# Second attention of a two-layer kernel: bf16 parts from the projection, row maxima split in PSUM, denominators one tile earlier, GpSimd adds in halves

## Chip, cores, metric

One NeuronCore of a Trainium2 (trn2) chip runs the whole program. The metric is the device time of one execution in microseconds (us). The kernel before took 5778.03 us (median of three runs, 5774.61 to 5786.84).

## What is computed

Two transformer layers on 4096 tokens (2 x 2048) of width 256. Only the second layer's attention, and the projection that feeds it, are changed:

```python
qk = x @ W_qk                      # x: layer-normed, 2 x 2048 x 256
q, k = jnp.split(qk, 2, axis=-1)   # 8 heads of 64
v = x @ W_v                        # 8 heads of 32
dots = einsum('bhid,bhjd->bhij', q, k) * 64 ** -0.5
bias = conv[:, clip(j - i, -10, 10) + 10]       # per head
attn = softmax(dots + bias, axis=-1)
out = einsum('bhij,bhjd->bhid', attn, v) @ W_out + b_out
```

The softmax subtracts a row maximum. The kernel computes it in a first pass over all keys, ahead of the pass that makes the probabilities.

## The kernel before, in words

`build` (L2238) runs ten stages, each ended by a barrier of all engines. The change touches two of them.

`project_qkv1` (L1427) takes eight chunks of 512 tokens. For each it makes eight pieces m of Q (m < 4) and K on TensorE (L1516), four PSUM banks in turn; ScalarE copies each piece out (L1487), SyncE stores it to QA1 or KA1 (L1468); then V (L1522), copied by VectorE (L1500). TensorE takes a bank again when the copy of four pieces ago is done.

`relative_attention` (L1534) has 16 steps s: one batch, four heads (two pairs p), 512 queries. Four steps in a row share their keys. A step has 16 tiles J of 128 keys. Two things run interleaved in it:

- the **main pass** of step s. Per tile: `scores` for each pair p (L1804 float32 Q.K, then L1809 a small bf16 product that adds far bias and minus the row maximum from tile `qx`) into `t_ps`; near the diagonal VectorE's `band` (L1890) adds the bias; ScalarE takes exp into one of three buffers `probs` (L1754); `product` with V (L1820) accumulates in `pv_ps`; GpSimd adds the tile to `total` (L1703), 15 adds a step;
- the **maxima** of the next step, in 32 units of two heads x 128 queries x 512 keys: `max_unit` on TensorE is six bf16 products (L1788) of high and middle parts `qs` and `ks` into the one buffer `max_ps`; VectorE reduces it (L1911, or L1902 with the diagonal's bias). Two units per tile, `LAG = 4` tiles ahead, so the last one of step s+1 is at tile 11 of step s. The first 32 + 8 units run before the first tile.

Every engine follows an order written out by hand. TensorE's loop for tile J:

```python
scores(J + 1, 0); late units; scores(J + 1, 1)
max_unit(first); product(J); max_unit(second)
```

so the exp of tile J + 1 runs around the product of tile J. Beside this:

- at tile 11 TensorE's `turn_maxima` (L1794) waits for VectorE's `maxima` (L1914: two adds of the far bias, L1917, a reduce, and four operations that split the maximum into three bf16 parts), turns the 48 columns into rows in `max_ps`; ScalarE copies them (L1728, after its exps of tile 12) and issues two DMAs into `qx` (L1735), which `scores` of the next step's tile 0 waits for;
- at tile 1 of the next step `sums` (L1832) multiplies `total` by ones into `max_ps`, ScalarE copies it (L1724), VectorE takes reciprocals at tiles 2 to 5 (L1940) and the output at tile 6 (L1947);
- parts `qs`: ScalarE's `q_parts` (L1711) and VectorE's `q_rest` (L1880) at tiles 9 and 10; `ks` once per four steps, `k_parts` (L1718) and `k_rest` (L1884) at tiles 5, 6, 14, 15 of steps with s % 4 == 2;
- SyncE's queue holds all other loads, in an order of its own, and the store of the output (L1641).

## Time and profile before

| | us |
|---|---|
| median of three runs | 5778.03 |
| the profiled execution, its own time | 5785.29 |
| its span, first to last instruction | 5783.7 |
| `project_qkv1` in it | 3754 to 3910 |
| `relative_attention`, units before the first tile | 4116 to 4260 |
| `relative_attention`, the 16 steps | 4260 to 5740 |
| mean granted TensorE clock | 0.824 of 2.4 GHz |

All times in the rows are microseconds from the span's start. A timeline row has start, busy time, engine, line, operation, output <- input, shapes, count, and in brackets the idle time of the engine before it with what ended it. PE is TensorE, DVE VectorE, ACT ScalarE, POOL GpSimd, SP SyncE; a trailing q is an engine's sequencer.

### The profile page before, as it was taken

What the parts mean: (1) busy time and instruction counts of PE and PEld (TensorE: products, weight loads), DVE (VectorE), ACT (ScalarE), POOL (GpSimd) and SP (SyncE); (2) the same over time, 40 slices, a digit from 0 to 9 for tenths busy, and PEclk for the clock granted to TensorE, in tenths of its full rate; (3) what the DMA queues carried; (4) which work ended last, traced back from release to release, by engine and by line L of the source; (5) the groups of instructions that cost most, each with busy time, mean ns of one, the idle gap of its engine ahead of it and who ended that gap; (6) DMA issues with size and microseconds to landing.
All of it is one profiled execution on the core that took longest, in us unless ns stands there. A gap on an engine that the chain in (4) does not pass through costs nothing. (4 is left out here: it accounts for less than half of the span.)

```text
span 5783.7 us, 62936 instructions
## 1 busy us (share of the span) xinstructions
PE 4084.8 (71%) x20549; PEld 1785.7 (31%) x20549; DVE 3279.1 (57%) x7342; ACT 2235.0 (39%) x2944; POOL 2118.5 (37%) x1079
## 2 busy tenths in 40 slices
PE   4325777838677367768677778498578788888886
PEld 2213454625455311112121112352122232222223
DVE  4314696918769456768566677302255655655551
ACT  1015354444526125536544637222123333333332
POOL 0020101110110424435433436101037677777685
PEclk9666799967989657769767878798779999999998
DMA  4630202121120423131123320142300010000002
GB/s 171 222 126 32 84 31 88 62 100 42 62 99 20 161 73 102 38 97 31 41 75 87 86 71 10 68 173 89 104 1 10 8 33 10 30 10 8 10 5 93
DMA packets 222113, 385.34 MB, mean 67 GB/s; under 512 B 36032, under 2 KB 160444, under 8 KB 210672
## 3 DMA queue, kind: packets, MB, share of 16 engines
q1 hardware_dynamic: 194560, 245.48, 13.9%
q0 software_dynamic: 24752, 135.43, 6.5%
q8 instruction: 164, 2.69, 0.2%
q14 instruction: 141, 1.16, 0.1%
q10 hardware_dynamic: 2496, 0.59, 0.0%
HBM read 239.07 MB, written 141.77 MB: 66 GB/s over the span
## 5 line engine op out<-in xcount | busy, mean ns | idle before, releaser
L1703 POOL TENSOR_TENSOR a_total<-a_total,a_probs 128x2048 f32<-128x2048 f32 x224 | 1016.5, 4538 | 299.0 <-ACT a_probs L1754 290.8
L1079 POOL TENSOR_TENSOR a_probs<-a_probs,a_FFT 128x1024 f32<-128x1024 f32 (+1 forms) x320 | 653.5, 2043 | 932.1 <-ACT a_probs L1144 931.3
L1278 DVE CUSTOM_DVE_ANT_0 a_trash<-a_max_ps,a_FF 128x512 f32<-128x512 f32 (+3 forms) x1280 | 732.6, 607 | 209.6 <-PE a_max_ps L1183 180.3
L1754 ACT ACTIVATE a_probs<-a_t_ps 128x1024 f32<-128x1024 f32 x512 | 513.8, 1024 | 729.4 <-PE a_t_ps L1809 403.6
L1183 PE MATMUL a_max_ps<-a_kg,a_qg 96*128 96x512 bf16 (+3 forms) x1280 | 522.8, 447 | 297.2 <-DVE a_part_max L1278 180.9
L1911 DVE TENSOR_REDUCE a_part_max<-a_max_ps 128x2 f32<-128x1024 f32 x384 | 470.5, 1225 | 365.3 <-PE a_max_ps L1788 363.6
L1788 PE MATMUL a_max_ps<-a_ks,a_qs 64*128 64x512 bf16 x3072 | 453.1, 404 | 205.6 <-DVE a_part_max L1911 127.7
L814 PE MATMUL e_count_ps<-s_FFT,ident_bf 128*128 128x256 bf16 (+1 forms) x2976 | 431.4, 297 | 230.5 <-DVE s_FFT L883 230.5
L1804 PE MATMUL a_t_ps<-a_qg,a_kg 64*128 64x512 f32 x2048 | 566.8, 633 | 32.8 <-ACT a_probs L1754 32.8
L1163 ACT ACTIVATE a_probs<-a_probs 128x2048 f32<-128x2048 f32 (+1 forms) x320 | 527.9, 1651 | 26.8 <-ACT a_nmT L1136 22.7
L1204 PE MATMUL a_t_ps<-a_qg,a_kg 99*128 99x512 bf16 (+3 forms) x1280 | 412.6, 425 | 113.8 <-DMA a_qg<-a_nmT 100.1
L1325 DVE TENSOR_TENSOR a_probs<-a_t_ps,a_FFT 128x1024 f32<-128x1024 f32 (+1 forms) x320 | 339.6, 1061 | 262.4 <-PE a_t_ps L1204 262.2
L1144 ACT ACTIVATE a_probs<-a_t_ps 128x1024 f32<-128x1024 f32 (+1 forms) x320 | 287.0, 897 | 348.3 <-PE a_t_ps L1204 348.3
L616 POOL COPY e_row_now<-e_row_index 128x1 uint32<-128x1 uint32 x26 | 20.8, 800 | 1044.0 <-PE e_y_ps L803 1044.0
L814 PEld LDWEIGHTS e_count_ps<-s_FFT,ident_bf 128*128 128x128 bf16 x2976 | 278.0, 106 | 387.7 <-DVE s_FFT L883 302.5
L1217 PE MATMUL a_pv_ps<-a_probs,a_vg 128*32 128x512 f32 (+3 forms) x2560 | 332.8, 596 | 45.5 <-ACT a_probs L1163 45.3
L1183 PEld LDWEIGHTS a_max_ps<-a_kg,a_qg 96*128 96x128 bf16 x1280 | 129.0, 103 | 725.0 <-DVE a_part_max L1278 590.2
L718 ACT ACTIVATE s_FFT<-s_upper,s_act_cand 128x512 bf16<-128x512 int16 (+3 forms) x248 | 337.7, 1362 | 8.1
L1788 PEld LDWEIGHTS a_max_ps<-a_ks,a_qs 64*128 64x128 bf16 x3072 | 132.9, 98 | 636.0 <-DVE a_part_max L1911 317.7
L788 PE MATMUL e_h_ps<-e_xsT,e_w 128*128 128x256 f32 x768 | 224.0, 422 | 117.2 <-ACT e_xsT L703 117.2
L883 DVE TENSOR_SCALAR s_FFT<-s_upper,s_cand 128x640 bf16<-128x640 int16 (+2 forms) x558 | 291.5, 552 | 13.0
L1820 PE MATMUL a_pv_ps<-a_probs,a_vg 128*32 128x512 f32 x2048 | 273.4, 606 | 2.2 <-ACT a_probs L1754 2.2
(289 smaller groups left out, 5331.8 us busy)
## 6 DMA issues: line engine op xcount, KB each, us to landing
a_qg<-QS SPq DMA_DIRECT2D x32, 384.0 KB, 9.6
a_kg<-KS SPq DMA_DIRECT2D x8, 1536.0 KB, 9.4
a_vg<-V SPq DMA_DIRECT2D x12, 1024.0 KB, 13.9
a_kg<-KS SPq DMA_DIRECT2D x8, 1152.0 KB, 10.9
XT<-l_ln_xt SPq DMA_DIRECT2D x16, 512.0 KB, 2.6
p_xt<-XT POOLq DMA_DIRECT2D x16, 512.0 KB, 4.2
V<-p_v SPq DMA_DIRECT2D x8, 1024.0 KB, 6.3
QA<-p_full SPq DMA_DIRECT2D x32, 256.0 KB, 3.8
```

The costliest lines, as they stand in the source:

```text
L814: m = pe.matmul(count_ps[:, t, 0:w], c.ident_bf[:], marks[t][:, lo:lo + w], start=(lo == 0), stop=(lo + w == n_keys))
L1079: pool.tensor_tensor(out, out, FFT[:, J:J + 1, c0:CHUNK].broadcast_to([P, 2, CHUNK - c0]), ALU.subtract).then_inc(t_added[1], 1)
L1163: act.activation(probs[:, buffer(s, J), :, c0:CHUNK], probs[:, buffer(s, J), :, c0:CHUNK], ACT.Exp).then_inc(exp_done, 1)
L1183: pe.matmul(max_ps[:, k % 2, 0:w], qg[0:ROWS, u, h, t * P:(t + 1) * P], kg[0:ROWS, u, h, ch * CHUNK:ch * CHUNK + w], start=True, stop=True ...
L1204: m = pe.matmul(t_ps[:, h, c0:CHUNK], kg[0:KR, u, h, J * P:(J + 1) * P], qg[0:KR, u, h, c0:CHUNK], start=True, stop=True)
L1278: dve.tensor_tensor_reduce(trash[:, k % 2, 0:w], max_ps[:, k % 2, 0:w], FF[:, t, ch * CHUNK:ch * CHUNK + w], 1.0, -BIG, ALU.subtract, ALU.max,
L1325: dve.tensor_tensor(probs[:, buffer(s, J), 0:2, c0:CHUNK], t_ps[:, 0:2, c0:CHUNK], FFT[:, J:J + 1, c0:CHUNK].broadcast_to([P, 2, CHUNK - c ...
L1703: pool.tensor_tensor(total[:, s % 2], before, probs[:, n % 3], ALU.add).then_inc(added, 1)
L1754: act.activation(probs[:, n % 3, hs, :], t_ps[:, hs, :], ACT.Exp).then_inc(exp_done, 1)
L1788: m = pe.matmul(max_ps[:, odd, :], qs[rows, s % 2, qp, p, queries], ks[rows, kp, p, keys], start=(qp == 0 and kp == 0), stop=(qp == 1))
L1804: pe.matmul(t_ps[:, 2 * p + odd, :], kg[rows, w % 2, p, J * P:(J + 1) * P], qg[rows, s % NQ, p, :], start=True, stop=False)
L1911: dve.tensor_reduce(part_max[:, p, :, t, ch], max_ps[:], AX.X, ALU.max).then_inc(max_done, 1)
```

## The change

- **Projection.** ScalarE first writes each piece as bf16 (`parts[:, m, 0]`), then the float32 copy; VectorE subtracts the one from the PSUM value for the middle part (64 `scalar_tensor_tensor`); SyncE stores both parts to QS1 or KS1, 64 further DMAs of 256 KB. A bank is free again when VectorE is done.
- **Parts.** `q_parts`, `q_rest`, `k_parts`, `k_rest` go; SyncE loads `qs` and `ks` from QS1 and KS1. In the queue they stand ahead of the float32 keys and queries.
- **First units.** The first 32 + 10 units rotate over three buffers (`max_ps` and both halves of `t_ps`). `turn_maxima(0)` stands after unit 1 of step 1.
- **Maxima.** `LAG` is 5, so the last unit is at tile 10. The far bias is added by ScalarE at its tile 12 (`far_maxima`, 4 or 8 small operations); VectorE makes only the negated maximum (tile 12); TensorE turns it as float32 at tile 13, into `pv_ps`; ScalarE takes the high part after its exps of tile 13 and the middle part after those of tile 14; VectorE's two subtractions stand at its tiles 13 and 14. SyncE issues three DMAs into `qx`, each when its part is ready.
- **Denominators.** `sums` moves from tile 1 to tile 0; the last tile's probabilities go to it directly (a second set of four products), so GpSimd adds 14 tiles. The second unit of tile 0 moves on to the next tiles.
- **GpSimd** adds each tile in two halves, one per pair of heads, and ScalarE's wait for a buffer is per half.

```diff
+                        sp.wait_ge(mid_ready, ch * 8 + m + 1 + 1)
+                        sp.dma_start((QS1 if m < 4 else KS1)[bass.ds(b * 2 + m % 4 // 2, 1), :, :, m % 2, bass.ds(t0, CHUNK)].rearrange("a p c t -> (a p) c t"),
+                                     parts[:, m]).then_inc(full_stored[m], 16)
...
+                    act.activation(parts[:, m, 0], proj_ps[:, m % 4, :], ACT.Copy, scale=SCALE if m < 4 else 1.0).then_inc(high_ready, 1)
...
+                        dve.wait_ge(full_ready, ch * 8 + m + 1 + 1)
+                        dve.scalar_tensor_tensor(parts[:, m, 1], proj_ps[:, m % 4, :], SCALE if m < 4 else 1.0, parts[:, m, 0],
+                                                 ALU.mult, ALU.subtract).then_inc(mid_ready, 1)
...
-                            pe.wait_ge(full_ready, ch * 8 + m - 3 + 1)
+                            pe.wait_ge(mid_ready, ch * 8 + m - 3 + 1)
...
-    LAG = 4
+    LAG = 5
...
+        turned_ps = lambda s: pv_ps[0:4 * GH, s % 2, 0:P]
+        rest_ps = lambda s: pv_ps[0:4 * GH, s % 2, P:2 * P]
...
+        unit_ps = lambda s, k, early: (max_ps[:], t_ps[:, 0:2], t_ps[:, 2:4])[(s * NU + k) % 3 if early else 0]
...
+            def load_ks(w, p):
+                if w:
+                    sp.wait_ge(max_done, (4 * w - 1) * NU + (p + 1) * NU // NP)
+                sp.dma_start(ks[:, :, p, :], KS1[w, :, :, p, :]).then_inc(ks_loaded[p], 16)
+            def load_qs(s):
+                if s > 1:
+                    sp.wait_ge(max_done, (s - 1) * NU)
+                sp.dma_start(qs[:, s % 2], QS1[s // 4, :, :, :, (s % 4) * CHUNK:(s % 4 + 1) * CHUNK]).then_inc(qs_loaded[s % 2], 16)
+            def load_rows(s):
+                if s == 0:
+                    sp.wait_ge(hot_set, 4)
+                if s > 1:
+                    sp.wait_ge(t_ready, (s - 1) * 2 * NT)
+                for part, split in enumerate((nm_high, nm_mid, nm_low)):
+                    sp.wait_ge(split, s + 1)
+                    sp.dma_start(qx[ONE + part:64 + ONE + part + 1:64, s % 2].rearrange("o p (t k) -> o (p t) k", k=P),
+                                 nmT[:, part, :]).then_inc(rows_loaded, 16)
+            load_ks(0, 0)
+            load_qs(0)
...
+            load_ks(0, 1)
+            load_qs(1)
...
+            load_rows(0)
             for s in range(NSTEP):
+                renewed = s % 4 == 2 and s // 4 + 1 < NB * NG
+                if s + 2 < NSTEP and not renewed:
+                    load_qs(s + 2)
...
+                    load_ks(s // 4 + 1, 0)
+                    load_qs(s + 2)
...
+                if renewed:
+                    load_ks(s // 4 + 1, 1)
+                if s + 1 < NSTEP:
+                    load_rows(s + 1)
...
-                for J in range(1, NT):
+                for J in range(1, NT - 1):
...
-                        pool.wait_ge(added, sums_of(s, J - 1))
-                    before = probs[:, (n - 1) % 3] if J == 1 else total[:, s % 2]
-                    pool.tensor_tensor(total[:, s % 2], before, probs[:, n % 3], ALU.add).then_inc(added, 1)
+                    for p in range(NP):
...
+                        pool.wait_ge(exp_done, n * 2 + p + 1)
+                        if J > 1:
+                            pool.wait_ge(added, added_by(s, J - 1, p))
+                        before = probs[:, (n - 1) % 3, hs] if J == 1 else total[:, s % 2, hs]
+                        pool.tensor_tensor(total[:, s % 2, hs], before, probs[:, n % 3, hs], ALU.add).then_inc(added, 1)
...
-                act.activation(qs[:, s % 2, 0], qg[:, s % NQ], ACT.Copy).then_inc(q_high, 1)
...
-                act.activation(ks[:, 0, p], kg[:, w % 2, p], ACT.Copy).then_inc(k_high, 1)
...
-            def maxima_rows(s):
+            def far_maxima(s):
+                act.wait_ge(max_done, (s + 1) * NU)
+                for p in range(NP):
+                    for odd in range(2):
+                        h = group(s) * GH + 2 * p + odd
+                        for keys, rel in far_sides(s):
+                            m = act.activation(part_max[:, s % 2, odd, p, :, keys], part_max[:, s % 2, odd, p, :, keys], ACT.Identity,
+                                               bias=cb[:, h, rel:rel + 1])
+                m.then_inc(far_added, 1)
...
                 act.wait_ge(nm_turned, s + 1)
-                act.activation(nmT[:], max_ps[0:48, 0, 0:P], ACT.Copy).then_inc(nm_copied, 1)
...
-                    act.dma_start(qx[64 * odd + ONE:64 * odd + ONE + 3, s % 2].rearrange("c p (t k) -> c (p t) k", k=P),
-                                  nmT[24 * odd:24 * odd + 24, :]).then_inc(rows_loaded, 16)
...
+                if s > 0:
+                    act.wait_ge(rows_loaded, s * 48)
+                act.activation(nmT[:, 0, :], turned_ps(s), ACT.Copy).then_inc(nm_high, 1)
+            def mid_maxima(s):
+                act.wait_ge(nm_rest, s + 1)
+                act.activation(nmT[:, 1, :], rest_ps(s), ACT.Copy).then_inc(nm_mid, 1)
...
-                    if n >= 3:
-                        act.wait_ge(added, sums_of((n - 3) // NT, (n - 3) % NT))
...
+                        if n >= 3 and (n - 3) % NT < NT - 1:
+                            act.wait_ge(added, added_by((n - 3) // NT, (n - 3) % NT, p))
...
-                    if J == SUMS_AT and s > 0:
+                    if J == 1 and s > 0:
                         copy_sums(s - 1)
-                    if s % 4 == 2 and s // 4 + 1 < NB * NG:
-                        if J == 5:
-                            k_parts(s // 4 + 1, 0)
-                        if J == NT - 2:
-                            k_parts(s // 4 + 1, 1)
-                    if J == LAST_UNIT - 2 and s + 2 < NSTEP:
-                        q_parts(s + 2)
-                    if J == LAST_UNIT + 1 and s + 1 < NSTEP:
-                        maxima_rows(s + 1)
+                    if s + 1 < NSTEP:
+                        if J == LAST_UNIT + 2:
+                            far_maxima(s + 1)
+                        if J == LAST_UNIT + 3:
+                            high_maxima(s + 1)
+                        if J == LAST_UNIT + 4:
+                            mid_maxima(s + 1)
...
+                if early:
+                    if s * NU + k >= 3:
+                        pe.wait_ge(max_done, s * NU + k - 2)
+                else:
                     pe.wait_ge(max_done, s * NU + k)
-                if k == 0 and s > 1:
-                    pe.wait_ge(nm_copied, s)
-                if k == 2 * (LAG + SUMS_AT) + 1 and s > 1:
+                if k == 2 * LAG + 1 and s > 1:
                     pe.wait_ge(sums_copied, s - 1)
...
-                pe.matmul(max_ps[0:48, 0, 0:P], nm_parts[:].rearrange("p a c b t -> p (a c b t)"), c.ident_bf[:], start=True, stop=True).then_inc(nm_turned, 1)
+                pe.wait_ge(neg_ready, s + 1)
+                if s > 1:
+                    pe.wait_ge(y_done, s - 1)
+                pe.transpose(turned_ps(s), neg_max[:].rearrange("q o p t -> q (o p t)"), c.ident[:]).then_inc(nm_turned, 1)
...
-                pe.wait_ge(added, sums_of(s, NT - 1))
...
+                pe.wait_ge(added, added_by(s, NT - 2, NP - 1))
...
-                for h in range(GH):
-                    m = pe.matmul(max_ps[32 * h:32 * h + 32, 0, :], c.ones[:, 0:32], total[:, s % 2, h, :], start=True, stop=True,
-                                  tile_position=(0, 32 * h))
+                for last in range(2):
+                    for h in range(GH):
+                        m = pe.matmul(max_ps[32 * h:32 * h + 32, 0, :], c.ones[:, 0:32],
+                                      probs[:, (s * NT + NT - 1) % 3, h, :] if last else total[:, s % 2, h, :],
+                                      start=(last == 0), stop=(last == 1), tile_position=(0, 32 * h))
                 m.then_inc(sums_ready, 1)
...
-                max_unit(0, k)
-            turn_maxima(0)
-            pe.wait_ge(nm_copied, 1)
+                max_unit(0, k, early=True)
...
-                max_unit(1, k)
+                max_unit(1, k, early=True)
+                if k == 1:
+                    turn_maxima(0)
+            pe.wait_ge(max_done, NU + 2 * LAG)
...
-                        for u in late:
-                            max_unit(*u)
-                        late = []
+                        if J > 1:
+                            for u in late:
+                                max_unit(*u)
+                            late = []
                         scores(*following, 1)
+                    more, late = late + more, []
                     if more:
                         max_unit(*more[0])
                     product(s, J)
-                    if J == SUMS_AT and s > 0:
+                    if J == 0 and s > 0:
                         sums(s - 1)
                         late = more[1:]
-                    elif len(more) > 1:
-                        max_unit(*more[1])
-                    if J == LAST_UNIT and s + 1 < NSTEP:
+                    else:
+                        if len(more) > 1:
+                            max_unit(*more[1])
+                        late = more[2:]
+                    if J == LAST_UNIT + 3 and s + 1 < NSTEP:
                         turn_maxima(s + 1)
...
-                dve.tensor_tensor(qs[:, s % 2, 1], qg[:, s % NQ], qs[:, s % 2, 0], ALU.subtract).then_inc(q_mid, 1)
...
-                dve.tensor_tensor(ks[:, 1, p], kg[:, w % 2, p], ks[:, 0, p], ALU.subtract).then_inc(k_mid, 1)
...
+            def neg_maxima(s):
+                dve.wait_ge(far_added, s + 1)
                 if s > 0:
                     dve.wait_ge(nm_turned, s)
...
-                dve.wait_ge(nm_steps, n + 6)
-                dve.tensor_tensor(nm_parts[:, :, 2], by_row(nm_rest), nm_parts[:, :, 1], ALU.subtract).then_inc(nm_ready, 1)
+                dve.tensor_reduce(neg_max[:], part_max[:, s % 2], AX.X, ALU.max, negate=True).then_inc(neg_ready, 1)
+            def rest_maxima(s):
+                dve.wait_ge(nm_high, s + 1)
+                dve.tensor_tensor(rest_ps(s), turned_ps(s), nmT[:, 0, :], ALU.subtract).then_inc(nm_rest, 1)
+            def low_maxima(s):
+                dve.wait_ge(nm_mid, s + 1)
+                dve.tensor_tensor(nmT[:, 2, :], rest_ps(s), nmT[:, 1, :], ALU.subtract).then_inc(nm_low, 1)
...
-                        m.then_inc(far_set, 1)
-            dve.wait_ge(far_set, 7)
-            k_rest(0, 0)
-            q_rest(0)
-            k_rest(0, 1)
...
-                        if p == 0:
+                        if p == 0 and J > 1:
...
-                    for i, u in enumerate(more):
-                        if i and J == SUMS_AT and s > 0:
-                            late = [u]
-                        else:
-                            max_unit(*u)
-                    if s > 0 and SUMS_AT < J <= SUMS_AT + 4:
-                        turn_over(s - 1, J - SUMS_AT - 1)
-                    if s > 0 and J == SUMS_AT + 5:
+                    more, late = late + more, []
+                    now = 1 if J == 0 and s > 0 else 2
+                    for u in more[:now]:
+                        max_unit(*u)
+                    late = more[now:]
+                    if s > 0 and 2 <= J < 6:
+                        turn_over(s - 1, J - 2)
+                    if s > 0 and J == 6:
                         outputs(s - 1)
-                    if J == LAST_UNIT and s + 1 < NSTEP:
-                        maxima(s + 1)
-                    if s % 4 == 2 and s // 4 + 1 < NB * NG:
-                        if J == 6:
-                            k_rest(s // 4 + 1, 0)
-                        if J == NT - 1:
-                            k_rest(s // 4 + 1, 1)
-                    if J == LAST_UNIT - 1 and s + 2 < NSTEP:
-                        q_rest(s + 2)
+                    if s + 1 < NSTEP:
+                        if J == LAST_UNIT + 2:
+                            neg_maxima(s + 1)
+                        if J == LAST_UNIT + 3:
+                            rest_maxima(s + 1)
+                        if J == LAST_UNIT + 4:
+                            low_maxima(s + 1)
```

## Rows read from the trace of the kernel before

**Rows 1.** Busy time by stage: projection, first units, 16 steps

```profile
core 0: us, PE busy (x) PEld busy (x) DVE busy (x) ACT busy (x) POOL busy (x), PEclk, DMA share, GB/s
3754.00:3910.00 156.00, 139.73 (x384) 73.67 (x384) 9.80 (x8) 38.21 (x64) 5.75 (x10) 0.95 0.48 170
...
4116.00:4260.00 144.00, 58.41 (x241) 11.73 (x243) 59.99 (x94) 7.27 (x6) 14.31 (x12) 0.50 0.26 86
4260.00:5722.00 1462.00, 1235.74 (x8085) 422.10 (x8087) 813.72 (x1248) 549.29 (x562) 1077.43 (x238) 0.95 0.04 13
```

**Rows 2.** Waits of TensorE, 4262 to 5740 (us in total, times, longest)

```profile
PE a_max_ps L1794 <- DVE a_nm_parts L1932: 66.4, 15, 5.8
```

**Rows 3.** Timeline: product of tile 0 of steps 1, 14 and 15

```profile
4354.31 1.06 PE L1820 MATMUL a_pv_ps<-a_probs,a_vg 128*32 128x512 f32 x8
...
5578.14 1.06 PE L1820 MATMUL a_pv_ps<-a_probs,a_vg 128*32 128x512 f32 x8
...
5660.62 1.07 PE L1820 MATMUL a_pv_ps<-a_probs,a_vg 128*32 128x512 f32 x8
```

**Rows 4.** Timeline: step 1, products of tiles 10 and 11

```profile
4409.39 1.06 PE L1820 MATMUL a_pv_ps<-a_probs,a_vg 128*32 128x512 f32 x8
...
4410.78 0.82 PE L1788 MATMUL a_max_ps<-a_ks,a_qs 64*128 64x512 bf16 x6 [0.33 <-DVE a_part_max L1911]
...
4412.78 2.04 ACT L1754 ACTIVATE a_probs<-a_t_ps 128x1024 f32<-128x1024 f32 x2 [2.90 <-PE a_t_ps L1809]
...
4414.33 1.06 PE L1820 MATMUL a_pv_ps<-a_probs,a_vg 128*32 128x512 f32 x8
```

**Rows 5.** Timeline: step 1, the turn of the maxima, to the product of tile 12

```profile
4412.78 2.81 DVE L1880 TENSOR_TENSOR a_qs<-a_qg,a_qs 128x1024 bf16<-128x1024 f32 x1
...
4421.26 0.30 PE L1794 MATMUL a_max_ps<-ident_bf,a_nm_parts 128*48 128x128 bf16 x1 [3.57 <-DVE a_nm_parts L1932]
...
4421.60 0.27 ACT L1728 ACTIVATE a_nmT<-a_max_ps 48x128 bf16<-48x128 f32 x1 [6.78 <-PE a_max_ps L1794]
...
4426.18 1.07 PE L1820 MATMUL a_pv_ps<-a_probs,a_vg 128*32 128x512 f32 x8
```

**Rows 6.** Timeline: step 2, VectorE beside GpSimd

```profile
4484.88 4.36 DVE L1884 TENSOR_TENSOR a_ks<-a_kg,a_ks 128x2048 bf16<-128x2048 f32 x1
...
4505.81 0.45 DVE L1890 TENSOR_TENSOR a_t_ps<-a_t_ps,a_bk 128x274 f32<-128x274 f32 x1
...
4516.17 4.50 POOL L1703 TENSOR_TENSOR a_total<-a_total,a_probs 128x2048 f32<-128x2048 f32 x1 [3.29 <-ACT a_probs L1754]
...
4517.54 3.29 DVE L1917 TENSOR_TENSOR a_part_max<-a_part_max,a_far 128x32 f32<-128x32 f32 x2
```

**Rows 7.** Timeline: step 1, tile 1, the sums of step 0

```profile
4360.83 1.07 PE L1832 MATMUL a_max_ps<-a_total,ones 128*32 128x512 f32 x8 [0.50 <-DVE a_part_max L1902]
...
4363.51 2.08 PE L1804 MATMUL a_t_ps<-a_qg,a_kg 64*128 64x512 f32 x4 [1.62 <-ACT a_probs L1754]
```

**Rows 8.** Timeline: first unit reduced, last unit made before the first tile

```profile
4148.01 0.69 DVE L1902 CUSTOM_DVE_ANT_0 a_trash<-a_max_ps,X 128x512 f32<-128x512 f32 x1
...
4258.88 1.46 PE L1788 MATMUL a_max_ps<-a_ks,a_qs 64*128 64x512 bf16 x6 [1.33 <-DVE a_part_max L1911]
```

**Rows 9.** DMA issues: KB each, median us from issue to landing

```profile
a_bk<-EXT SPq DMA_DIRECT2D x1, 584.0 KB, 20.1
...
Y1T<-a_yT SPq DMA_DIRECT2D x16, 256.0 KB, 2.3
```

**Rows 10.** Timeline: projection, one copy of ScalarE

```profile
3774.72 0.60 ACT L1487 ACTIVATE p_full<-p_proj 128x512 f32<-128x512 f32 x1 [1.12 <-PE p_proj L1516]
```

**Rows 11.** Groups by form, GpSimd: two inputs, 128 x 1024, first attention

```profile
L1079 POOL TENSOR_TENSOR a_probs<-a_probs,a_FFT 128x1024 f32<-128x1024 f32 x224 | 530.6, 2370 | 817.5 <-ACT a_probs L1144 817.5
```

**Rows 12.** Timeline: the last 14 adds and the last sums

```profile
5668.47 65.14 POOL L1703 TENSOR_TENSOR a_total<-a_total,a_probs 128x2048 f32<-128x2048 f32 x14 [1.67 <-ACT a_probs L1754]
...
5733.66 1.94 PE L1832 MATMUL a_max_ps<-a_total,ones 128*32 128x512 f32 x8 [10.26 <-POOL a_total L1703]
```

More of the change, by code:

```diff
@@ L1438, in project_qkv1 @@
         full = sb("p1_full", [P, 8, CHUNK])
+        parts = sb("p1_parts", [P, 8, 2, CHUNK], BF16)
         v_sb = sb("p1_v", [P, 2, 4, D])
@@ L1492, in _ @@
             dve.sem_inc(v_copied, 1)
+            dve.sem_inc(mid_ready, 1)
             for u in range(2):
@@ L1913, in maxima @@
[L1913 to L1923 removed]
+                dve.tensor_reduce(part_max[:, s % 2, :, p, t, ch], unit, AX.X, ALU.max).then_inc(max_done, 1)
```

152 lines of the change are left out of this document (59 added, 93 removed).

## The prediction, as it stood before the result was known

> **What bounds the kernel now.** First the busy time by stage [rows 1]. In the 16 steps TensorE is busy 1236 of 1462 us at a granted clock of 0.95, GpSimd 1077, VectorE 814, ScalarE 549: TensorE is nearest to its limit. In the 144 us of the first units nobody is: TensorE 58, VectorE 60, at a clock of 0.50, since one buffer lets only one of the two work. Then the waits [rows 2]: TensorE stood 66 us at the turn of the maxima. The timeline shows how that sits in a step. I write T(J) for the start of the product of tile J. From T(0) of step 1 to T(0) of step 14 [rows 3] are (5578.1 - 4354.3) / 13 = 94.1 us per step. An undisturbed tile takes 4.94 (4409.39 to 4414.33) [rows 4], others up to 5.16; I take 5.0, so 16 tiles are 80 and the **excess is 14 us a step**. It has these places:
> - tile 11, 11.85 instead of 5 (4414.33 to 4426.18) [rows 4, 5]: `q_rest` holds VectorE for 2.81, then TensorE waits 3.57 for the chain of six small operations;
> - the sums at tile 1: they cost TensorE 1.07, and behind them it waits 1.62 for the exp that stands behind ScalarE's copy. Then four score products take 2.08, about twice those of a quiet tile: the low level, 1.2 GHz [rows 7];
> - `k_rest`, 4.36 of VectorE in 3 of the 13 steps, and in steps like 2 the two small adds of the far bias take 3.29. They end about when the GpSimd add ends that began before them (4516.17 + 4.50 = 4520.67, 4517.54 + 3.29 = 4520.83) [rows 6].
>
> **The change part by part.** TensorE's order within a tile stays, and so does the wait of 0.33 on one buffer [rows 4], so the quiet tile stays at 5.0.
>
> *First units, -60.* Before, the first reduce starts at 4148.0, and the last unit is made at 4258.9, with the scores behind it at about 4259.7. After, VectorE waits for the two bias tables. The one that lands last took 20.1 from its issue [rows 9], to about 4140; ahead of it now go 1.5 MB of parts for 0.5 less of everything else, about 1.5 us, then four small operations: first reduce at 4142. There are 42 units instead of 40. With three buffers VectorE sets the pace: 31 plain ones at 1.27, 11 with the diagonal at 1.35 (two of 0.69, overlapping a little) [rows 8], corrections 0.7: 55. `turn_maxima(0)` after unit 1 of step 1 waits for VectorE and drains the buffers, about 1.8, and three small operations 0.8. Scores start at 4142 + 57.6 = 4199.6, 60 earlier. If TensorE stayed at its low level with 1.46 a unit [rows 8], 42 x 1.46 = 61 and the gain is 56; with nothing drained it is 62. The float32 loads that moved back in SyncE's queue have 50 us until the scores.
>
> *Parts.* `q_parts`, `q_rest`, `k_parts` and `k_rest` disappear from the steps. Their loads stand in SyncE's queue where that queue has waited long, and their buffers come free a step ahead: nothing.
>
> *Sums, still +3.0 a step.* They start at T(0) + 1.4, in place of the second unit, and are now 2.13 (twice 1.07) [rows 7]. They need GpSimd's add of tile 14, done by then: two halves at 2.37 [rows 11] are 4.7, less than a tile, and there is no 15th. ScalarE has finished exp 1 at T(0) + 0.5, copies while TensorE makes the scores of tile 2, and nobody waits. T(1) is 1.5 late. The deferred unit comes into tile 2, between its two scores, with two waits on the one buffer: 1.5 more. Ends: 2.1 (sums alone) to 5 (as before).
>
> *Turn, +1.9 a step.* ScalarE is a tile ahead of TensorE: its exps of tile 13 end at T(12) + 0.5 (2.04 of exp from 4412.78, the product of the tile ahead at 4414.33) [rows 4]. Then it meets `high_maxima`, which waits for a turn that TensorE makes behind the second unit of tile 13, at T(13) + 2.2 to 2.5 (the turn took 0.30 before) [rows 5]. Queued behind it on ScalarE are the exps of tile 14, due at T(13) - 1.5. They run after the copy (0.27) [rows 5], the first until T(13) + 3.9, and TensorE wants it at T(13) + 2.05. Before, turn and copy stood so that ScalarE's wait cost nothing. `far_maxima`, at most 8 x 0.27, stands at tile 12 in a gap of 2.9; it ends before the next exp is due. ScalarE's two DMA issues per step go to SyncE; behind `load_rows` stand there only loads that wait for the step's last scores anyway: nothing.
>
> *Rows, +2.8 a step.* The low part is made by VectorE behind its units of tile 14, at T(14) + 3.7. The DMA behind it lands 2.3 after its issue (nearest row: a store of 256 KB) [rows 9], at T(14) + 6.0. TensorE wants the rows in the middle of the first scores of the next step, at T(14) + 3.1. Ends: 2.3 (a DMA shorter by 0.5) to 4.5. *The upper end* comes from the row nearest in size, VectorE's small adds at 3.29 beside GpSimd [rows 6], which would delay the low part by up to a GpSimd half, 2.4. I take 0.2, since an operation with one input in PSUM took its usual 0.45 while GpSimd was adding [rows 6]. The Trainium skill, SBUF — State Buffer, "Who interferes with whom", says that a VectorE instruction with at most one SBUF input does not contend with GpSimd and one with two does. By that rule the lower value holds, by the far-bias row the sum would be about 1.2 x 14 = 17 us more.
>
> *Clock, +1.7 a step.* Waits of 1.62 [rows 7] and 3.57 [rows 5] are followed by products at the low level, which cost about 1.9 each. For the two new waits of 1.4 and 2.8 I take 0.4 and 1.3. Ends: 0 and 3.8.
>
> Excess after: 3.0 + 1.9 + 2.8 + 1.7 = 9.4 instead of 14, **-4.6 a step, -60 over 13 steps**. Step 0 had no sums and one turn; its two new waits give about the same, 0. Step 14 (82.5 us) [rows 3] has units only to tile 10: one fewer tile with units (-1.6), the rest as above, -6. Step 15 is set by GpSimd: 14 adds in 65.1 [rows 12] and one more before them. After, 14 tiles in halves at 4.7 are 66, from the first exp: 7 less. The last sums wait for them and are two sets at the low level, 2 x 1.94 [rows 12]: 2 more. Together -5.
>
> *Projection, +1.* A piece takes 0.60 + 1.12 = 1.72 [rows 10], set by TensorE. ScalarE now needs 2 x 0.60, VectorE 0.69 behind it: a bank is free 2.1 after its product, and TensorE returns after 5.2. The DMAs are busy 0.48 [rows 1] with 25 MB; 16.8 MB more bring them to about 0.8. The last stores may land a little later. Ends: 0, and 20 if the queue fell behind.
>
> **Sum:** -60 - 60 - 6 - 5 + 1 = -130. The profiled execution took 5785.3 (span 5783.7), so 5655; the median of before is 7.3 below it, which gives **5648**.
>
> **Rivals.**
> - *The new waits are hidden.* ScalarE or TensorE run less tightly than I read, turn and rows cost nothing and the clock holds: -6.4 x 14 = -90, 5558. For it: the maxima are complete at tile 10, four tiles before use. Against: the hand-written order puts three hand-overs at the ends of tiles 12, 13 and 14.
> - *Given back by the clock.* Each of the three places drops TensorE to 1.2 GHz for its usual 1.9: +4.0 x 14, 5704. For: a wait of 1.62 did it once. Against: at the same wait some steps show the fast level.
> - *Slower than before.* The low level lasts: where TensorE starts a tile slow, doubling its 4.8 us of work (1236 / 256) [rows 1] adds some 4.5 us a tile. One whole tile at each of three places is 13.5 instead of 1.7 a step, +165, 5813. It decides from 130 / 14 = 9.3 us a step, two whole tiles. Against: after the wait at tile 1 the low level was gone within a tile.
> - *The halves hold things up.* Two halves would need over 6 us per tile to fill a step of 89 with 14 tiles; the half of 2.37 [rows 11] excludes it outside step 15.
>
> **How the numbers follow.** Forecast 0.60 (own range 5615 to 5690), hidden 0.17, given back by the clock 0.15, slower 0.04, else 0.04. The range 5572 to 5710 holds the forecast, the clock case and part of the first rival. A difference under 0.2%, 12 us, can't be told from none. Faster 0.94, same 0.02, slower 0.04.
>
> **What would show it.** First score products near 4200. In a step: tiles of 4.94; sums of about 2.1 behind the product of tile 0; ScalarE idle some 7 us before its 16-partition copy and TensorE idle 1.4 on exp 14; TensorE idle 2.5 to 3 on the rows; steps of 88 to 91. No VectorE operation stretched by GpSimd. Wrong: steps under 85 or over 93, a projection over 160 us, scores after 4206.

## The result and the profile after

The kernel after takes **5623.0 us** (median; 5610.4 to 5633.1) against 5782.1 of the kernel before (5774.6 to 5786.8): a ratio of 0.9725, 95% interval 0.970 to 0.975, faster by 159 us. The profiled execution took 5627.9 (span 5626.3), 157.4 less than the one of before.

Busy time by stage, after (the view of [rows 1]): projection, first units, steps 1 to 13, step 14, step 15.

```profile
core 0: us, PE busy (x) PEld busy (x) DVE busy (x) ACT busy (x) POOL busy (x), PEclk, DMA share, GB/s
3755.00:3910.00 155.00, 139.74 (x384) 73.76 (x384) 54.07 (x72) 69.46 (x128) 6.33 (x17) 0.95 0.81 278
...
4114.00:4199.50 85.50, 46.63 (x287) 14.00 (x287) 52.44 (x89) 5.83 (x11) 14.73 (x13) 0.76 0.56 189
...
4286.90:5432.70 1145.80, 1014.12 (x6883) 344.00 (x6882) 630.87 (x1016) 446.47 (x536) 848.51 (x365) 0.99 0.08 26
5432.70:5507.90 75.20, 69.40 (x469) 23.21 (x470) 36.25 (x61) 33.30 (x39) 64.76 (x28) 1.00 0.01 5
5507.90:5584.00 76.10, 56.28 (x330) 15.62 (x328) 12.22 (x20) 30.97 (x32) 64.77 (x28) 0.88 0.02 7
```

The stage before the first product fell from 151.4 to 85.5. The 13 middle steps fell from 94.1 to 1145.8 / 13 = 88.1 each, and TensorE's mean granted clock in them is 0.99, against 0.95 over the steps of before [rows 1]. In the projection the DMA engines are busy 0.81 of the time instead of 0.48, and it takes no longer.

Products of tile 0 of steps 0, 1, 14 and 15, timeline of after (the view of [rows 3]):

```profile
4199.48 1.06 PE L1874 MATMUL a_pv_ps<-a_probs,a_vg 128*32 128x512 f32 x8
...
4286.89 1.07 PE L1874 MATMUL a_pv_ps<-a_probs,a_vg 128*32 128x512 f32 x8
...
5432.67 1.06 PE L1874 MATMUL a_pv_ps<-a_probs,a_vg 128*32 128x512 f32 x8
...
5507.86 1.07 PE L1874 MATMUL a_pv_ps<-a_probs,a_vg 128*32 128x512 f32 x8
```

First units, after (the view of [rows 8]): the first, two plain ones back to back, the drain at the turn, the first scores.

```profile
4140.21 0.69 DVE L1957 CUSTOM_DVE_ANT_0 a_trash<-a_max_ps,X 128x512 f32<-128x512 f32 x1
...
4147.19 1.22 DVE L1966 TENSOR_REDUCE a_part_max<-a_max_ps 128x2 f32<-128x1024 f32 x1
4148.32 1.22 DVE L1966 TENSOR_REDUCE a_part_max<-a_t_ps 128x2 f32<-128x1024 f32 x1
...
4182.24 2.51 DVE L1966 TENSOR_REDUCE a_part_max<-a_t_ps 128x2 f32<-128x1024 f32 x2 [1.88 <-PE a_t_ps L1840]
...
4192.25 1.15 PE L1858 MATMUL a_t_ps<-a_qg,a_kg 64*128 64x512 f32 x4 [2.65 <-DVE a_part_max L1957]
```

From the first reduction to the first scores (4140.21 to 4192.25) 42 units and the turn take 52.0, of which VectorE is busy 49.9: VectorE is the bound, and reductions back to back start every 1.13.

The end of step 9, after: products of tiles 13, 14 and 15 (L1874), with what stands between, and GpSimd's last add of the step.

```profile
5058.46 1.07 PE L1874 MATMUL a_pv_ps<-a_probs,a_vg 128*32 128x512 f32 x8
...
5060.61 0.28 PE L1848 MATMUL a_pv_ps<-ident,a_neg_max 128*16 128x128 f32 x1
5060.93 0.27 ACT L1786 ACTIVATE a_nmT<-a_pv_ps 16x128 bf16<-16x128 f32 x1 [7.07 <-PE a_pv_ps L1848]
...
5062.15 1.13 PE L1858 MATMUL a_t_ps<-a_qg,a_kg 64*128 64x512 f32 x4 [1.26 <-ACT a_probs L1807]
5062.17 4.66 POOL L1762 TENSOR_TENSOR a_total<-a_total,a_probs 128x1024 f32<-128x1024 f32 x2 [4.65 <-ACT a_probs L1807]
...
5065.15 1.07 PE L1874 MATMUL a_pv_ps<-a_probs,a_vg 128*32 128x512 f32 x8
...
5068.63 0.27 DVE L1980 TENSOR_TENSOR a_nmT<-a_pv_ps,a_nmT 16x128 bf16<-16x128 f32 x1
...
5070.57 0.61 PE L1863 MATMUL a_t_ps<-a_qx,a_kx 64*128 64x512 bf16 x2 [2.36 <-DMA a_qx<-a_nmT]
5070.97 1.91 PE L1858 MATMUL a_t_ps<-a_qg,a_kg 64*128 64x512 f32 x4
...
5074.23 1.06 PE L1874 MATMUL a_pv_ps<-a_probs,a_vg 128*32 128x512 f32 x8
```

Two new waits are to be seen. ScalarE stood 7.07 before the turn's copy; the exps queued behind it were late, and TensorE waited 1.26 for one: 6.69 from product 13 to product 14. Then TensorE waited 2.36 for the DMA of the rows and came back at the low level (granted clock 0.57 from 5070 to 5074; 1.91 for four score products that take 1.02 to 1.13 otherwise): 9.08 to product 15. Read off the products of all steps 1 to 13, the interval at the turn is 6.68 or 6.77 each time. That at the rows is 7.36 to 7.45 in three steps and 8.32 to 9.15 in ten, in the mean 8.5; the wait before it is 2.24 to 2.36 in all of them, so what parts the three from the ten is the clock.

The sums of step 4, after (the view of [rows 7]): they stand behind the product of tile 0, and ScalarE's exp is not late.

```profile
4640.63 1.07 PE L1888 MATMUL a_max_ps<-a_total,ones 128*32 128x512 f32 x8 [0.50 <-DVE a_part_max L1957]
4641.49 1.07 PE L1888 MATMUL a_max_ps<-a_probs,ones 128*32 128x512 f32 x8
4642.48 1.13 PE L1858 MATMUL a_t_ps<-a_qg,a_kg 64*128 64x512 f32 x4
4642.61 0.60 ACT L1770 ACTIVATE a_sums<-a_max_ps 128x512 f32<-128x512 f32 x1 [3.00 <-PE a_max_ps L1888]
```

### The profile page after: what moved, and what is told of

Read it like the earlier page. It is cut to its first block and busy times, and to the rows that moved or that the text cites. A ratio compares the mean times of both kernels' runs of the same rounds, so it can differ in the third digit from the quotient of the medians.

```text
span 5626.3 us, 64212 instructions
## 1 busy us (share of the span) xinstructions
PE 4053.1 (72%) x20677; PEld 1776.7 (32%) x20677; DVE 3222.1 (57%) x7311; ACT 2260.1 (40%) x3096; POOL 2075.2 (37%) x1287
## 5 line engine op out<-in xcount | busy, mean ns | idle before, releaser
L1762 POOL TENSOR_TENSOR a_total<-a_total,a_probs 128x1024 f32<-128x1024 f32 x416 | 968.9, 2354 | 162.0 <-ACT a_probs L1807 161.3
L1966 DVE TENSOR_REDUCE a_part_max<-a_max_ps 128x2 f32<-128x1024 f32 x363 | 445.0, 1226 | 345.0 <-PE a_max_ps L1840 343.4
L1858 PE MATMUL a_t_ps<-a_qg,a_kg 64*128 64x512 f32 x2048 | 538.8, 605 | 25.5 <-ACT a_probs L1807 22.8
L1840 PE MATMUL a_max_ps<-a_ks,a_qs 64*128 64x512 bf16 x2904 | 404.1, 385 | 121.4 <-DVE a_part_max L1966 68.1
L1874 PE MATMUL a_pv_ps<-a_probs,a_vg 128*32 128x512 f32 x2048 | 275.7, 610 | 2.3 <-ACT a_probs L1807 2.3
```

The source lines that it names most:

```text
L1762: pool.tensor_tensor(total[:, s % 2, hs], before, probs[:, n % 3, hs], ALU.add).then_inc(added, 1)
L1840: m = pe.matmul(unit_ps(s, k, early)[:, odd, :], qs[rows, s % 2, qp, p, queries], ks[rows, kp, p, keys], start=(qp == 0 and kp == 0), stop ...
L1858: pe.matmul(t_ps[:, 2 * p + odd, :], kg[rows, w % 2, p, J * P:(J + 1) * P], qg[rows, s % NQ, p, :], start=True, stop=False)
L1966: dve.tensor_reduce(part_max[:, s % 2, :, p, t, ch], unit, AX.X, ALU.max).then_inc(max_done, 1)
```

## The experiments

**The theory.** ScalarE's order is written a tile ahead of TensorE's. A copy that ScalarE makes beside tile J, of something that TensorE makes beside tile J, holds ScalarE's exps for most of a tile; beside tile J + 1 its wait is short enough that TensorE gets every exp in time. The change sets this right for the sums and wrong for the turn. The gains come from the rotation, from taking VectorE's operations with two SBUF inputs out of the steps, from the shorter chain and from the place of the sums. The rivals: GpSimd's halves bring the gain of the steps; the new waits come from a chain that is late as a whole. "The chain" is the way of the maxima from the last unit to the rows in `qx`: far bias, negation, turn, high, middle and low part.

The means are read off the product of tile 0 in each trace (steps 1 to 13, as in [rows 3]); "first product" counts from the start of the stage.

| kernel | median us (range) | a step | first product |
|---|---|---|---|
| before | 5782 (5775 to 5787) | 94.1 | 151.4 |
| after | 5623 (5610 to 5633) | 88.1 | 85.5 |
| rotation alone, in before | 5717 (5715 to 5719) | 94.0 | 90.2 |
| before without the middle parts | 5734 (5717 to 5741) | 90.5 | 151.2 |
| before, GpSimd in halves | 5760 (5755 to 5760) | 92.2 | 151.5 |
| after, one PSUM buffer | 5686 (5675 to 5699) | 88.3 | 152.4 |
| after, GpSimd whole tiles | 5629 (5624 to 5637) | 88.4 | 86.1 |
| after, sums at tile 1 | 5653 (5640 to 5656) | 89.6 | 85.4 |
| after, turn early | 5588 (5582 to 5594) | 86.1 | 84.5 |
| after, whole chain a tile earlier | 5583 (5578 to 5591) | 85.1 | 83.2 |
| after, chain early, ScalarE's copies left in place | **5551** (5548 to 5558) | 83.2 | 85.8 |

**1. Chain early, ScalarE's copies left in place.** First ScalarE's order, then TensorE's, then VectorE's; `high_maxima` and `mid_maxima` stay:

```diff
-                        if J == LAST_UNIT + 2:
+                        if J == LAST_UNIT + 1:
                             far_maxima(s + 1)
                         if J == LAST_UNIT + 3:
                             high_maxima(s + 1)
...
-                    if J == LAST_UNIT + 3 and s + 1 < NSTEP:
+                    if J == LAST_UNIT + 2 and s + 1 < NSTEP:
                         turn_maxima(s + 1)
...
-                        if J == LAST_UNIT + 2:
+                        if J == LAST_UNIT + 1:
                             neg_maxima(s + 1)
-                        if J == LAST_UNIT + 3:
+                        if J == LAST_UNIT + 2:
                             rest_maxima(s + 1)
-                        if J == LAST_UNIT + 4:
+                        if J == LAST_UNIT + 3:
                             low_maxima(s + 1)
```

> The kernel after the change with the chain of the negated maxima one tile earlier where the ScalarE order allows it: negation beside tile 11 of the loop in place of 12, PE's turn beside tile 12 in place of 13, the copy of the high parts still behind tile 13 of ScalarE, the rest beside 12, the low parts beside 13. Theory (a copy of ScalarE placed beside the same tile number as PE's turn waits almost a tile, because ScalarE is written a tile ahead of PE; with the turn one tile earlier it waits for nothing): the interval of 6.7 us at the turn becomes 5.0 and that of 8.7 us before the products with the rows becomes about 5.0 to 5.4, so 1.7 plus 3.5 in each of 14 steps, some 73 us less than the kernel after: about 5550 us. Rival A (the late rows only follow from their transfer and its landing, not from the place of the chain): the turn's 1.7 goes, the rows' wait moves but stays, about 5600. Rival B (the waits are taken up again elsewhere, the negation now waits for the last unit of maxima): no change, 5620 to 5630.

Measured: 5550.9 (ratio to before 0.961, 0.959 to 0.962), 72 less than after, as the theory said. Timeline of its step 5, products of tiles 12 to 15, the chain, and GpSimd's adds beside it:

```profile
4672.97 11.59 POOL L1762 TENSOR_TENSOR a_total<-a_total,a_probs 128x1024 f32<-128x1024 f32 x5
...
4674.18 1.07 PE L1874 MATMUL a_pv_ps<-a_probs,a_vg 128*32 128x512 f32 x8
...
4676.55 0.28 PE L1848 MATMUL a_pv_ps<-ident,a_neg_max 128*16 128x128 f32 x1
...
4676.76 1.13 PE L1858 MATMUL a_t_ps<-a_qg,a_kg 64*128 64x512 f32 x4
4676.86 0.27 ACT L1786 ACTIVATE a_nmT<-a_pv_ps 16x128 bf16<-16x128 f32 x1 [2.13 <-PE a_pv_ps L1848]
...
4679.76 1.06 PE L1874 MATMUL a_pv_ps<-a_probs,a_vg 128*32 128x512 f32 x8
...
4683.15 0.27 DVE L1980 TENSOR_TENSOR a_nmT<-a_pv_ps,a_nmT 16x128 bf16<-16x128 f32 x1
...
4684.70 1.06 PE L1874 MATMUL a_pv_ps<-a_probs,a_vg 128*32 128x512 f32 x8
...
4689.64 1.06 PE L1874 MATMUL a_pv_ps<-a_probs,a_vg 128*32 128x512 f32 x8
```

TensorE goes on with scores at once behind the turn. The intervals are 5.58 and twice 4.94: the turn costs what TensorE does for it, and the low part is in time: it starts 1.55 before the product of tile 14 (4683.15 against 4684.70), where in after it starts 3.48 behind it. GpSimd's five adds run back to back to 4684.56: the low part stands inside an add here and in all 15 steps that make it, and takes 0.27 to 0.28 there. This version beats both kernels.

**2. Turn early, rest and low parts left late.**

The diff of 1 without its last two changes, those of `rest_maxima` and `low_maxima`.

> As the last, but the rest and the low parts stay where the change put them (beside tiles 13 and 14), only the far maxima, the negation and PE's turn are one tile earlier. Theory: the turn's wait alone goes, 1.7 us in each of 14 steps, some 24 us, to about 5600; the wait before the products with the rows stays at 2 to 4 us a step. Rival (late rows come from the late turn): both waits go, about 5550.

Measured: 5588.0, 35 less than after, against 24 expected. In its trace the turn's interval is 5.35 to 5.57 in steps 1 to 13, and that at the rows 7.35 to 8.97. So the rows' wait is its own, from the place of the low part, and not the turn's consequence. The step gave 2.1 instead of 1.7: 1.3 at the turn (TensorE's own work for it stays), and 0.8 at the rows, where the mean interval is 7.7 instead of 8.5: behind the same wait (2.23 to 2.35) the low level follows in four steps of 13 and not in ten. Whether the earlier turn did that or chance is not shown.

**3. The whole chain a tile earlier, the copies too.**

The diff of 1, and in ScalarE's order:

```diff
-                        if J == LAST_UNIT + 3:
+                        if J == LAST_UNIT + 2:
                             high_maxima(s + 1)
-                        if J == LAST_UNIT + 4:
+                        if J == LAST_UNIT + 3:
                             mid_maxima(s + 1)
```

> The kernel after with its whole chain of the negated maxima one tile earlier, the copy of the high parts too (behind ScalarE's tile 12, where PE's turn now is), the rest and the low parts as in the fastest kernel so far. Theory (a copy of ScalarE beside the same tile number as PE's turn holds ScalarE's next exponentials by 1.7 us, wherever the pair stands): the interval at the turn is 6.7 us, one tile earlier than before, and not the 5.4 us of the kernel in which only the copy stayed behind; the rows are in time in both, so 1.3 us in each of 15 steps, 5567 to 5573 us against 5551. Rival (the turn's wait came from the chain being late in the step, and goes once all of it is earlier): 5545 to 5555.

Measured: 5582.7, 32 more than in experiment 1. This decides for the theory: apart from ScalarE's two copies the orders are those of experiment 1, and the wait at the turn is back. The timeline of its steps 5 and 6 shows the same wait twice, with its two prices:

```profile
4681.81 0.27 ACT L1786 ACTIVATE a_nmT<-a_pv_ps 16x128 bf16<-16x128 f32 x1 [5.38 <-PE a_pv_ps L1848]
...
4683.04 1.13 PE L1858 MATMUL a_t_ps<-a_qg,a_kg 64*128 64x512 f32 x4 [1.26 <-ACT a_probs L1807]
...
4765.90 0.27 ACT L1786 ACTIVATE a_nmT<-a_pv_ps 16x128 bf16<-16x128 f32 x1 [6.12 <-PE a_pv_ps L1848]
...
4767.13 1.54 PE L1858 MATMUL a_t_ps<-a_qg,a_kg 64*128 64x512 f32 x4 [1.26 <-ACT a_probs L1807]
...
4768.88 1.92 PE L1858 MATMUL a_t_ps<-a_qg,a_kg 64*128 64x512 f32 x4
```

Windows of the same kernel, behind the one and the other; the granted clock is the third number from the end:

```profile
4683.00:4686.00 3.00, 2.96 (x18) 1.19 (x18) 0.12 (x1) 2.52 (x4) 2.94 (x2) 1.00 0.01 3
4767.00:4771.00 4.00, 3.87 (x12) 1.40 (x14) 0.12 (x1) 2.16 (x4) 3.85 (x2) 0.59 0.01 2
```

The interval is 6.7 to 6.9 in nine of steps 0 to 13 and 8.4 to 8.5 in the five where the granted clock fell to the low level. The expectation left that out: I had priced the wait alone, and came out some 10 us low.

**4. One PSUM buffer for the first units**, `unit_ps = lambda s, k, early: max_ps[:]` and the wait for the reduction before.

> The kernel after with the first units of maxima on the one PSUM buffer of the others, in place of three in turn. Theory (the change's gain before the first product, 66 us, is the rotation: each unit waits for the reduction of the one before): 55 to 60 us slower than the kernel after, about 5680, all of it before the product of tile 0 of step 0, which stands some 145 us after the stage's start in place of 85.5. Rival (the gain came from the shorter work ahead of the first units, or from the direct maxima out of PSUM): less than 15 us slower.

**5. The rotation alone, put into the kernel before.**

```diff
+        unit_ps = lambda s, k, early: (max_ps[:], t_ps[:, 0:2], t_ps[:, 2:4])[(s * NU + k) % 3 if early else 0]
...
-                if s * NU + k > 0:
+                if early and s * NU + k >= 3:
+                    pe.wait_ge(max_done, s * NU + k - 2)
+                elif not early:
                     pe.wait_ge(max_done, s * NU + k)
...
+            pe.wait_ge(max_done, NU + 2 * LAG)
```

The products and the reductions of the first units go to `unit_ps` with it.

> The kernel before with the rotation of the first units over three PSUM buffers and nothing else of the change. Theory (the rotation is the gain before the first product, and needs no other part of the change): the start of the product of tile 0 of step 0 moves from 151.4 us after the stage's start to 85 to 92, the steps behind it stay as before, 59 to 66 us less, 5716 to 5723. Rival (VectorE's rests and the untouched chain ahead of the first maxima then take the place of the PSUM buffer as the bound): less than 40 us, over 5740.

Measured: 4 is 5685.9, 63 above after, with its first product at 152.4 (+66.9); 5 is 5716.6, 66 below before (ratio 0.989, 0.987 to 0.990), with its first product at 90.2 (-61.2) and steps of 94.0. One unit in the timeline of 4, TensorE and VectorE by turns:

```profile
4160.55 1.46 PE L1837 MATMUL a_max_ps<-a_ks,a_qs 64*128 64x512 bf16 x6 [1.33 <-DVE a_part_max L1963]
4162.06 1.23 DVE L1963 TENSOR_REDUCE a_part_max<-a_max_ps 128x2 f32<-128x1024 f32 x1 [1.56 <-PE a_max_ps L1837]
```

From either side the gain before the first product is the rotation; the rest of the change adds at most 5 us there. (In the profiled execution of 4 the stage ahead of the attention was 18 us shorter than in after, at a mean clock of 0.92 instead of 0.87; so its span shows less of this than the medians do.)

**6. GpSimd in whole tiles**, in after: one wait and one add per tile instead of two.

> The kernel after with GpSimd's additions of a whole tile (128 x 2048 elements) in place of two halves. Theory (nothing of VectorE's in the loop reads two operands of SBUF any more, and GpSimd has slack): within 5 us of the kernel after, 5620 to 5630. Rival (the halves let ScalarE's next exponentials start sooner, and bring part of the 6.0 us by which each step became shorter): 1 us or more in each of 15 steps, 5638 or more.

Measured: 5629.1, 6 above after, just outside the theory's 5; the ranges overlap (5624 to 5637 against 5610 to 5633). The steps are 88.4 against 88.1. Step 15, which GpSimd sets, is 2.3 longer to its last product. The halves are not the gain of the steps.

**7. The sums back at tile 1**, the last tile still direct: `J == 1` instead of `J == 0` for `sums` and the deferred unit.

> The kernel after with the sums and the third unit of maxima beside tile 1 of PE, as in the kernel before, while the last tile still goes to PE directly. Theory (ScalarE, a tile ahead, meets its copy of the sums behind its tile 1 and waits for sums that PE makes behind the product of tile 1): 1.5 to 2.5 us in each of 15 steps, 25 to 35 us slower than the kernel after, about 5650 to 5660. Rival (the place of the sums costs nothing, the work is the same): within 5 us.

Measured: 5652.5, 30 above after, as the theory said. In the traces the steps account for some 22 of it; 6 lie ahead of the stage, where the kernels are the same. Of the 1.5 by which a step is longer, 1.2 stand at tiles 0 and 1 themselves; most of the rest is the low level behind the turn, in three of the 13 steps. Timeline of its step 5:

```profile
4656.16 1.07 PE L1888 MATMUL a_max_ps<-a_probs,ones 128*32 128x512 f32 x8
4657.28 0.60 ACT L1770 ACTIVATE a_sums<-a_max_ps 128x512 f32<-128x512 f32 x1 [7.95 <-PE a_max_ps L1888]
...
4658.85 1.13 PE L1858 MATMUL a_t_ps<-a_qg,a_kg 64*128 64x512 f32 x4 [1.62 <-ACT a_probs L1807]
```

The wait of 1.62 of the kernel before [rows 7] is there again, to the hundredth. In after ScalarE waits only 3.00 before the same copy.

**8. Before, without the middle parts.** Left out: the middle parts of Q from step 2 on and of K from the second group on, so that the maxima are made from stale parts. `k_rest` is changed in the same way.

```diff
             def q_rest(s):
...
+                if s > 1:
+                    dve.memset(qs[:, s % 2, 1, 0, 0:8], 0.0).then_inc(q_mid, 1)
+                    return
```

> The kernel before, leaving out the middle parts of Q (from step 2 on) and of K (from the second group of steps on): a fill of a few elements stands in their place, the maxima are made from stale parts. Theory (VectorE's operations on two operands of SBUF wait for GpSimd's additions, and what is queued behind them is late): the parts are most of what each step lost, about 3 us in each of 15 steps, some 45 us less than the kernel before, about 5735. Rival A (only the waits of the chain of the maxima and of the sums count): less than 10 us. Rival B (the parts are the whole of the 6.0 us a step): 90 us.

Measured: 5734.1 (ratio 0.991, 0.988 to 0.994), 48 less than before, as the theory said. In the three steps with `k_rest` the interval of 11.2 to 11.7 at tile 7 is 4.94 now, and that of 15.3 to 15.6 at tile 11 is 11.3 to 12.1; in the other ten steps 0 to 3.8 us went at tile 11. Rival A and rival B are out. The run takes the operations out whole, so it does not part their own length from what GpSimd adds to it; the lines under 9 do.

**9. Before, GpSimd in halves.**

> The kernel before with GpSimd's additions in halves of 128 x 1024 elements. Theory (an operation of VectorE beside GpSimd waits for the end of GpSimd's instruction, and this wait becomes half as long): some 1 us in each of 15 steps, 5765 to 5780. Rival (halves let ScalarE go on sooner and bring most of the 6.0 us a step): 5700.

Measured: 5759.5 (0.996, 0.995 to 0.997), 22 less. That is some 6 us more than the theory's range allowed and far from the rival's. `q_rest` in before and here, shortest, median and longest in ns:

```profile
L1880 DVE TENSOR_TENSOR a_qs<-a_qg,a_qs x16: 1217/2682/3305, 4131.8 to 5543.6; 128x1024 bf16<-128x1024 f32 x16
```

```profile
L1882 DVE TENSOR_TENSOR a_qs<-a_qg,a_qs x16: 1217/1876/2526, 4130.8 to 5518.8; 128x1024 bf16<-128x1024 f32 x16
```

The two short ones, 1.22, ran ahead of the first tile with GpSimd idle. Each of the 14 others, in both kernels, ended 1.08 after the end of the GpSimd add that it met first, nearly its own length: it waited for that instruction and then ran. In the mean of all 16 it took 1.91 instead of 2.64. In after neither it nor `k_rest` is left in the steps, and there the halves are worth at most the 6 us of experiment 6.

**10 and 11. VectorE beside GpSimd, by itself.** In after, one more addition ahead of the negation, its result unused:

```diff
+                dve.tensor_tensor(spare[:], cb[:, 0:4, 0:8], cb[:, 4:8, 0:8], ALU.add)
```

first with whole tiles on GpSimd, then with halves.

> The kernel after with whole-tile additions on GpSimd and one more operation of VectorE for each step: an addition of two operands of SBUF, 128 x 32 elements, ahead of the negation, its result unused. Theory (such an operation waits while GpSimd adds): durations of up to 4.5 us where it falls beside an addition, some 0.1 to 0.2 where it doesn't, while the subtractions with one operand in PSUM stay at 0.27. Rival (the small size keeps it short): 0.1 to 0.2 us in every step.

> The same added operation of VectorE as in the run with whole-tile additions (two operands of SBUF, 128 x 32 elements, result unused), with GpSimd's additions in halves as in the kernel after. Theory (it waits for the end of one instruction of GpSimd): at most 2.35 us, the duration of a half, against the 3.86 measured with whole tiles. Rival (it waits for the end of GpSimd's work, not of an instruction): as long as with whole tiles, up to 3.9.

Each was run once, for the lengths of this operation. The added line, with whole tiles and with halves:

```profile
L1969 DVE TENSOR_TENSOR a_spare<-a_cb x16: 185/1702/3860, 4177.7 to 5500.6; 128x32 f32<-128x32 f32 x16
```

```profile
L1971 DVE TENSOR_TENSOR a_spare<-a_cb x16: 189/786/1518, 4179.3 to 5495.6; 128x32 f32<-128x32 f32 x16
```

Shortest, median and longest: 0.19, 1.70 and 3.86 with whole tiles, 0.19, 0.79 and 1.52 with halves, for 32 elements a partition. One of each, with the GpSimd add that it met:

```profile
4525.60 4.51 POOL L1761 TENSOR_TENSOR a_total<-a_total,a_probs 128x2048 f32<-128x2048 f32 x1 [0.66 <-ACT a_probs L1806]
4527.87 2.29 DVE L1969 TENSOR_TENSOR a_spare<-a_cb 128x32 f32<-128x32 f32 x1
```

```profile
4525.35 2.35 POOL L1763 TENSOR_TENSOR a_total<-a_total,a_probs 128x1024 f32<-128x1024 f32 x1
4526.24 1.51 DVE L1971 TENSOR_TENSOR a_spare<-a_cb 128x32 f32<-128x32 f32 x1
```

They end at 4530.11 and 4530.16, and at 4527.70 and 4527.75. In both runs all 15 cases beside an add are like this: the operation ended 0.05 after the GpSimd instruction that it met. Both rivals fall. The low part, of the same kind but with one operand in PSUM, is not held (experiment 1, 15 of 15 inside an add at 0.27 to 0.28).

In the trace with whole tiles the interval at the turn grew to 9.70 to 9.79 in steps 3, 7 and 11, from 6.68: TensorE waited 1.74 for VectorE there and then came to the low level (granted clock 0.82 to 0.83 over the tile). An operation that does 0.19 of work can cost a step 3 us, the smaller part by its hold and the rest by the clock.

## Why the prediction was right, and where its sizes were off

It forecast 5648 and a sum of -130; the median is 25 lower, and the profiled executions differ by -157. The four large terms came with the signs that were forecast; the first units and the steps were both undersized.

- **First units, forecast -60, measured -65.9 at the first product (-65 at the first scores).** That is beyond the end of 62 that the forecast gave. The first reduction starts 26.2 after the stage's start (forecast 25.3). The drain is 1.88 (1.8). The pace of VectorE was mis-sized: I took 1.27 for a plain unit and 1.35 for a diagonal one, a reduction's length and a gap. Back to back they start every 1.13 and 1.22, so 42 units and the turn took 52.0 instead of 57.6. Experiments 4 and 5 show the mechanism.
- **Sums, forecast +3.0, measured +2.9** (1.4 at tile 0, 1.5 at tile 1). Experiment 7 shows what their place is worth: 1.2 a step at the place itself, 1.5 with the clock elsewhere.
- **Turn, forecast +1.9, measured +1.7.** The mechanism, ScalarE's wait and the exps queued behind it, is the one of the text: idle 7.07 (forecast 7), TensorE 1.26 (1.4). Experiments 1 and 3 tell it from a chain that is late as a whole.
- **Rows, forecast +2.8 (its own terms, 6.0 less 3.1, give 2.9), measured 2.4 without the clock.** The low part was made 3.75 after the product of tile 14 (forecast 3.7), but the rows were there 1.67 after that instead of 2.3. The 256 KB store was too dear a stand-in for a small transfer; the result is near my lower end, 2.3. The question behind the upper end, whether GpSimd holds a small operation with one operand in PSUM, did not arise in this kernel, and that was luck: GpSimd now adds no tile 15, and in 14 of the 15 steps its last add had ended 1.7 to 1.8 before the low part started (in step 9 at 5066.83, against 5068.63). That it would not have been held is shown by experiment 1, 0.27 to 0.28 inside an add in 15 of 15; what two SBUF operands cost is shown by experiments 10 and 11. The Trainium skill, SBUF — State Buffer, "Who interferes with whom", says that a VectorE instruction with at most one SBUF input, outside the 2-port perf modes, does not contend with GpSimd, and that one with two contends with a GpSimd instruction that reads SBUF. These traces agree with both: 0.27 to 0.28 with one, a median of 1.70 against 0.19 alone with two.
- **Clock, forecast +1.7, measured 1.1.** Behind the turn it did not fall in steps 1 to 13 (forecast 0.4). Behind the rows it fell in ten of the 13, 1.1 in the mean (forecast 1.3).
- So the excess of a step over 80 is 8.1 instead of 9.4, and 13 steps gave **-78 instead of -60**. This is two thirds of the miss. Step 0 gave +1.2 (forecast 0), step 14 -7.3 (-6), step 15 -5.9 (-5), the projection 0.0 (+1). 3.0 less ahead of the projection, 0.3 more between it and the attention and 1.2 more in the output are no part of the change.

**The rivals.** "The new waits are hidden" did not happen, but experiment 1 made it true by moving the orders: 5551, where the rival was priced at 5558. "Given back by the clock" happened at one of the three places, and in part. Its premise was sound: in before the wait of 1.62 at the sums is the same in steps 1 to 14, and the low level follows in seven of them. The low level did not last: at the end of step 9 four products were slow, the next max unit took 1.19, and the product behind it 1.06. So nothing pointed to a kernel slower than before.

**The balance that a step's 6.0 hides.** From 94.1 to the 83.2 of experiment 1 is 10.9. By place in the two traces 8.1 stand at the turn, 1.5 at tile 7 (`k_rest`) and 1.3 at the sums. The middle parts are the 1.5 at tile 7 and 1.9 of those at the turn (experiment 8, whose step gave 0.3 more at tiles 0 and 1, 0.2 of it by the clock, low in five steps there instead of seven). The other 6.3 at the turn are left to the far-bias adds, the shorter chain and its new place, which no run took one by one. In experiment 8 the first far-bias add took 1.6 in the mean instead of its 0.18, so some 1.5 of the 6.3 was a hold by GpSimd; how the other 4.8 divide stays open. 4.9 were given back by the two new waits, 64 us over 13 steps.

## What to carry to other kernels

Where engines' orders are written by hand, note for each copy how many tiles its engine runs ahead of the one that feeds it, and put it behind that many more tiles: the place of ScalarE's two copies alone was worth 32 us here, and that of the whole chain 72. Price a wait twice, by its length and by what the clock does behind it, and price a back-to-back stream by the distance of its starts, not by the length of one instruction. A short VectorE operation with two SBUF operands beside a GpSimd that is always busy waits for the rest of the GpSimd instruction that it meets; an operand in PSUM avoids it.

## What the runs showed of the hardware

- The same wait of TensorE, 1.26 us, was followed by the low level (window at 0.59) in five of 14 steps of experiment 3 and by full speed (1.00) in the other nine. In after it was followed by the low level in one step of 14, in experiment 7 in four. The wait of 1.62 at the sums of before was followed by it in seven of 14. What decides it stays open.
- VectorE's reductions of 128 x 1024 from PSUM are recorded at 1.22 to 1.23 each but start every 1.13 when nothing holds them.
- A VectorE addition of two SBUF operands that met a GpSimd add ended 0.05 after that add, in 30 of 30 cases of experiments 10 and 11, up to 3.86 with whole tiles and up to 1.52 with halves.
- With one operand in PSUM a VectorE subtraction of 16 x 128 took 0.27 to 0.28 inside a GpSimd add, in 15 of 15 steps of experiment 1.
